# Layer-0 products, gathers and a 1-MB store of the first chunks take other places in a DLRM/CIN kernel

### What does this kernel compute?

```python
e = jnp.stack([tbl_0[ids[:, 0]], ..., tbl_38[ids[:, 38]]], axis=1)      # 512 x 39 x 16
h = x = e
for i, (W, b) in enumerate(zip(Ws, bs)):                                # 3 layers of 128
    z = jnp.einsum('bfd,bgd->bfgd', x, h)
    cur = relu(jnp.einsum('bfgd,fgl->bld', z, W.reshape(F0, Fk, L)) + b[None, :, None])
    if i != n - 1:
        h, direct = cur[:, :L // 2], cur[:, L // 2:]
    else:
        direct = cur
    outs.append(direct)
z = jnp.concatenate(outs, axis=1).sum(-1)
h = relu(concatenate([z, dense_ctx], 1) @ W_top1 + b_top1)
y = relu(h @ W_top2 + b_top2) @ W_top3
```

### What was edited?

On SyncE's queue the store of the tower's 1-MB partial sum (`pre_dram`) goes behind the first chunks' loads, and the loads of `xrep` stand in another order. VectorE makes the four layer-0 products of chunk 1, behind layer 1 of chunk 0, in place of GpSimd, and GpSimd makes two subtractions of chunk 0's layer 2 (`rest_b`) in place of VectorE. TensorE runs chunk 1's layer 0 ahead of chunk 0's layer 2 in place of in its middle. GpSimd's gathers, subtractions and products of the first pair, the places of the layer-0 products of chunks 2 and 3 on VectorE and the casts on ScalarE that go with them, are put in another order.

```diff
 # SyncE
-            sp.wait_ge(pre_left, TOP // P)
-            sp.dma_start(pre_dram.ap(), xr1[0]).then_inc(pre_stored, 16)
             store_x(0, 0)
             stored_x(0, 0)
             load_first_x0()
-            load_xrep(0, 0, range(3))
+            load_xrep(0, 0, range(NG1 - 1))
             store_x(0, 1)
-            load_xrep(0, 0, range(3, NG1))
+            load_xrep(0, 0, range(NG1 - 1, NG1))
             stored_x(0, 1)
             load_x0(0, 1)
             store_x(1, 0)
+            sp.wait_ge(pre_left, TOP // P)
+            sp.dma_start(pre_dram.ap(), xr1[0]).then_inc(pre_stored, 16)
...
                     if first and q == 0:
+                        load_xrep(0, 1, range(1, DOUBLE))
                         sp.wait_ge(pre_stored, 16)
                         sp.sem_inc(copies_begun, 1)
-                        load_xrep(0, 1, early)
+                        load_xrep(0, 1, range(1))
...
-                    if first:
-                        load_xrep(1, 0, range(1))
...
-                    load_xrep(i1, q1, range(1, DOUBLE) if first else early)
+                    load_xrep(i1, q1, early)
 # GpSimd
                     if start:
+                        begin_gather(1, 1)
+                        gather(1, range(4))
                         rest_b(1, 0, 1)
-                        begin_gather(1, 1)
-                        gather(1, range(NG))
+                        gather(1, range(4, NG))
                         make_rows(2, 0)
-                        pool.wait_ge(x0_loaded, 2 * ((1 + T0) * 16))
-                        for k in range(K0):
-                            product0(pool, k, z_second[k])
                         begin_gather(2, 0)
-                        gather(0, range(NG))
+                        gather(0, range(7))
+                        rest_b(2, 0, 1)
+                        rest_b(2, 0, 3)
+                        gather(0, range(7, NG))
                         make_rows(2, 1)
+                        rest0(pool, 2, 0)
+                        rest0(pool, 2, 1)
+                        product(2, 2)
+                        product(2, 3)
                         rest_b(1, 1, 1)
-                        rest0(pool, 2, 0)
-                        product(2, 2)
-                        rest0(pool, 2, 1)
-                        product(2, 3)
                         rest0(pool, 2, 2)
                         rest0(pool, 2, 3)
                         continue
                     if known(c, 1):
-                        rest_b(2, 1, 1)
                         rest0(pool, 3, 0)
                         product(3, 2)
+                        rest_b(2, 1, 1)
+                        rest0(pool, 3, 1)
                         rest_b(2, 1, 3)
-                        rest0(pool, 3, 1)
                     else:
                         if gathers:
                             begin_gather(i + 1 + q, 1 - q)
-                            gather(1 - q, range(0, 3))
+                            gather(1 - q, range(0, 2))
                         rest_b(1, c, 1)
                         if gathers:
-                            gather(1 - q, range(3, NG))
+                            gather(1 - q, range(2, NG))
 # VectorE
-                    in_1 = {1: second_products} if known(c, 1) else None
-                    in_2 = None
-                    if known(c, 0):
-                        in_2 = {2: lambda: rest_b(2, 0, 1), 4: lambda: rest_b(2, 0, 3)}
-                    elif known(c, 1):
-                        in_2 = {1: next_products}
+                    in_1 = {0: third_products} if known(c, 1) else None
+                    in_2 = {0: next_products} if known(c, 1) else None
...
-                    if not known(c, 0):
+                    if known(c, 0):
+                        dve.wait_ge(x0_loaded, 2 * ((1 + T0) * 16))
+                        for k in range(K0):
+                            product0(dve, k, z_second[k])
+                    else:
 # TensorE
                     if first and q == 0:
-                        second = next(banks)
-                        def second_layer0():
-                            pe.wait_ge(direct01_ready, 1)
-                            float_layer0(1, z_second, second)
-                        layer12(2, 0, (direct01_ready, 2), second_layer0)
+                        pe.wait_ge(direct01_ready, 1)
+                        float_layer0(1, z_second, next(banks))
+                        layer12(2, 0, (direct01_ready, 2))
                         continue
 # ScalarE, layer 1 and layer 2
-                            if g == 1:
+                            if g == 0:
                                 split0(2, 0)
                                 split0(2, 1)
-                            elif g >= 3:
-                                split0(2, g - 1)
+                            elif g in (2, 3):
+                                split0(2, g)
...
-                        if g == 2 and not start and not (last and q == 1):
+                        if g == 2 and not (last and q == 1):
                             layer0(c + 1, 1 - q)
-                        if g == 1 and known(c, 1):
-                            split0(3, 0)
-                        if g in (1, 4) and not last and not start:
+                        if known(c, 1):
+                            if g == 0:
+                                split0(3, 0)
+                                split0(3, 1)
+                            elif g == 3:
+                                split0(3, 2)
+                        elif g in (1, 4) and not last and not start:
                             split0(c + 2, 1 + g // 4)
-                    if start:
-                        layer0(1, 1)
```

More of the change, by code:

```diff
@@ L565, in group_rest @@
                                   ALU.subtract).then_inc(lo_made, 1)
-            def rest_b(layer, c, g):
-                dve.wait_ge(hib_made, pool_group(layer, c, g) + 1)
-                dve.tensor_tensor(hlb[:, 1], zb[:], hlb[:, 0].bitcast(F32), ALU.subtract).then_inc(lob_made, 1)
             def stage(layer, c, q, loaded=None, extra=None):
@@ L643, in next_products @@
                     def next_products():
-                        if not known(c, 0):
-                            dve.wait_ge(lo0_made, c * K0)
+                        dve.wait_ge(lo0_made, c * K0)
                         dve.wait_ge(x0_loaded, (c + 3) * ((1 + T0) * 16))
@@ L649, in next_products, with third_products @@
                         product0(dve, 1, z0[:, 1])
-                    def second_products():
+                    def third_products():
                         dve.wait_ge(x0_loaded, 3 * ((1 + T0) * 16))
@@ L722, in layer0, with layer12 @@
                     mm.then_inc(hl0_free, 1)
-            def layer12(layer, c, bank_read, between=None):
+            def layer12(layer, c, bank_read):
                 w, wf = ((w1_sb, w1f_sb), (w2_sb, w2f_sb))[layer - 1]
@@ L751, in layer12 @@
                 for g in range(NG1):
-                    if between is not None and g == 3:
-                        between()
                     if g == (NG1 - 1 if layer == 1 else 3):
```

### What did one profiled run look like?

One profiled execution on the slowest core, in us unless ns is written; L12 is line 12 of the kernel. 1 busy time (PEld: TensorE's weight loads), 2 busy tenths in 40 slices (PEclk: granted clock), 3 DMA queues, 4 the chain that ended last, 5 costly groups with the idle time before them and its releaser, 6 DMA issues.

```text
span 645.0 us, 7694 instructions
## 1 busy us (share of the span) xinstructions
PE 610.6 (95%) x1956; PEld 371.2 (58%) x1956; DVE 564.2 (87%) x509; ACT 296.8 (46%) x343; POOL 452.5 (70%) x312
## 2 busy tenths in 40 slices
PE   4388979899999999999999999999999999999998
PEld 1134546456665656666566656566666666665553
DVE  0357897899999899999999999999999999989882
ACT  1223254445545463636455454546364554544433
POOL 6758865598969888887879798887878772902120
PEclk9989899799999999999999999999999999999999
DMA  7799496676989969796979899796979697846600
GB/s 234 197 233 248 124 227 193 159 211 151 238 207 211 236 166 246 171 240 160 250 156 243 204 210 238 181 248 153 244 167 245 163 239 190 214 113 173 153 1 0
DMA packets 100937, 123.15 MB, mean 191 GB/s; under 512 B 41453, under 2 KB 44514, under 8 KB 100666
## 3 DMA queue, kind: packets, MB, share of 16 engines
q1 hardware_dynamic: 95802, 121.69, 75.3%
q0 software_dynamic: 5120, 1.29, 1.7%
HBM read 119.95 MB, written 2.98 MB: 191 GB/s over the span
## 4 chain that ended last, share of the span: by engine, by line
PE 76%; DVE 9%; SPq 5%; DMA 4%; issue 4%; ACT 2%; POOL 1%; DVEq 0%; POOLq 0%; ACTq 0%
PE acc L760 35%; PE acc L734 28%; PE acc L719 7%; DVE zf L536 3%; SPq L354 3%; DMA xb<-xT 2%; DVE z L262 2%; PE acc L701 2%; DVE zs L536 2%; SPq L332 2%; POOL emb L439 1%; DVE hl L564 1%; PE zs L848 1%; ACT h L866 1%; PE zs L793 1%
## 5 line engine op out<-in xcount | busy, mean ns | idle before, releaser
L734 PE MATMUL acc<-hl,w_sb 128*128 128x512 f32 x640 | 239.5, 496 | 0.5 <-ACT hl L896 0.5
L536 DVE TENSOR_TENSOR zf<-xrep,h 128x1024 f32<-128x1024 f32 x160 | 194.2, 1214 | 21.4 <-ACT h L866 21.3
L896 ACT CAST hl<-zs 128x1024 fp32r<-128x1024 f32 x112 | 113.6, 1014 | 173.0 <-DVE zs L536 129.8
L460 POOL TENSOR_TENSOR hlb<-zb,hlb 128x1024 fp32r<-128x1024 f32 x46 | 111.4, 2421 | 100.3 <-ACT hlb L889 99.8
L734 PEld LDWEIGHTS acc<-hl,w_sb 128*128 128x128 f32 x640 | 122.3, 192 | 95.1 <-issue 63.6
L760 PE MATMUL acc<-zf,w2f_sb 128*128 128x512 f32 x320 | 153.6, 602 | 6.0 <-DVE zf L536 5.9
L760 PE MATMUL acc<-zf,w1f_sb 128*128 128x512 f32 x320 | 153.0, 601 | 6.2 <-DVE zf L536 6.2
L439 POOL DMA_INDIRECT emb<-table,rows_sb x130 | 130.9, 1007 | 36.1 <-issue 35.3
L564 DVE TENSOR_TENSOR hl<-zs,hl 128x1024 fp32r<-128x1024 f32 x112 | 136.7, 1220 | 10.9 <-ACT hl L896 10.4
L270 POOL TENSOR_TENSOR hl<-z,hl 117x1024 fp32r<-117x1024 f32 (+1 forms) x56 | 120.5, 2153 | 24.9 <-ACT hl L878 24.9
L536 DVE TENSOR_TENSOR zs<-xrep,h 128x1024 f32<-128x1024 f32 x112 | 136.9, 1222 | 0.0
(11 more groups left out here) (55 smaller groups left out, 219.3 us busy)
## 6 DMA issues: line engine op xcount, KB each, us to landing
xrep<-xT SPq DMA_DIRECT2D x304, 256.0 KB, 6.2
xb<-xT SPq DMA_DIRECT2D x105, 234.0 KB
xrep<-xT SPq DMA_DIRECT2D x32, 128.0 KB
xa<-xT SPq DMA_DIRECT2D x16, 234.0 KB
emb<-table,rows_sb POOLq DMA_INDIRECT x130
xT<-emb SPq DMA_DIRECT2D x16, 72.0 KB, 2.3
pre_dram<-xrep SPq DMA_DIRECT2D x1, 1024.0 KB, 4.1
xrep<-pre_dram SPq DMA_DIRECT2D x1, 1024.0 KB, 10.1
```

Of the source, the lines that this page charges most:

```text
L460: pool.tensor_tensor(hlb[:, 1], zb[:], hlb[:, 0].bitcast(F32), ALU.subtract).then_inc(lob_made, 1)
L536: dve.tensor_tensor(dst, in0, h_of[layer][:].unsqueeze(1).to_broadcast([P, H, CN]), ALU.mult).then_inc(made, 1)
L734: mm = pe.matmul(bank[:], w[:, part_w, g, u, :], parts[:, part_z, u, :], start=False, stop=(stop and u == H - 1))
L896: act.copy(hl[:, made[0] % HL_RING, 0], zs[:, made[0] % 2]).then_inc(hi_made, 1)
```

### What were the times without the change?

| | |
|---|---|
| time, median of 3 runs | 646.55 us (643.91 to 647.83) |
| profiled execution: time, span | 646.83 us, 645.0 us |
| busy: TensorE, VectorE, GpSimd, ScalarE | 610.6, 564.2, 452.5, 296.8 us |
| chain of waits by engine | TensorE 76%, VectorE 9% |
| TensorE busy in 60-70, 90-100, 110-120 us | 7.24, 6.52, 7.07 of 10 us |
| TensorE busy in 200-280 us (VectorE) | 79.73 (76.74) of 80 us |
| granted clock in 50-60, 60-70, 90-100, 120-160, 160-280 us | 1.00, 0.83, 0.83, 0.92, 1.00 |

### What happened to the run time?

Change in run time: -1.4%.

The changed kernel takes 636.76 us (636.04 to 637.38, 4 runs) against 646.46 us: ratio 0.9857, 95% interval 0.9831 to 0.9883: faster by 9.7 us by the medians, by 1.4% (9.2 us) by the ratio. The profiled execution took 636.42 us, its span is 634.6 us (before 645.0).

The account below looks back on a forecast made before the run. TensorE, busy 79.73 of 80 us in the steady stretch, was taken as the bound, with time lost in the first chunks. Sum: 646.5 - 6.5 (TensorE's waits) - 1.5 (store) = 638.5 us, range 634.5 to 643.

Parts of the forecast that it names:

- the store: Start, SyncE's queue: xa's load takes 3.78 us on the chain; moving the 1-MB store behind the loads wins 1.5 us.
- From the end of chunk 0's layer 1 to group 2 (the third of five) of chunk 1's layer 1: TensorE's stretch of 34.2 us with 25.7 of work: 8.5 us lost, of which the change wins 6.5.
- VectorE's four products: Ahead of chunk 0's layer 2: chunk 1's layer-0 products, about 4 us, fill VectorE's idle 3.80 us.
- VectorE's waits for ScalarE: Chunk 0's layer 2: they go as two subtractions move to GpSimd, behind seven gathers, just in time; no separate size.
- The pair of products for chunk 3: Moved one group earlier, with the same VectorE work ahead of group 2: brings nothing.
- The pair for chunk 2: Took 4.52 us against GpSimd; one group earlier, it still holds TensorE for some 2 us.
- The rival forecast: Chunk 1's rows or GpSimd's subtractions late, both chunk 1 layers wait: over 8 us lost, 651 us; slower by over 1%: 0.05.
- That a lead lasts to the end: Steady stretch: TensorE is busy 79.73 of 80 us, so a lead won in the first chunks should last.

### Why was the prediction right, and where its sum was not?

The time was forecast at 638.5 us, 8 us under the kernel before, and came out at 636.76, 9.7 under. The main cause is the one the forecast rested on: in the first two chunks TensorE stood idle for about 3 us three times (2.76, 3.48 and 3.13 us, each for VectorE's products), and ran its next matmuls at a lower granted clock (0.85 to 0.98 over 20-us stretches from 60 to 140 us, after the change 1.00). The change cut that idle time from 9.4 to 3.5 us. In the two traces TensorE reaches chunk 3's layer 0 11.3 us sooner: 1.3 from the start, 5.9 of idle time, and 4.1 of matmul time (6.4 us less behind the gaps, where the clock was low, and some 2.3 more in short stops). That the sum came so near is in part luck: 1.5 us were counted for the store and do not show in the time, and a move that was put at nothing brought 3.5 us of the 11.3.

- **From the end of chunk 0's layer 1 to group 2 (the third of five) of chunk 1's layer 1** the forecast counted 34.2 us of time, 25.7 of work and 6.5 to win. It counted 4 of the faster matmuls in the first two groups where the timeline has 6, so the work is some 26.1 us. The stretch went from 34.2 to 28.7 us, 5.5 won. VectorE's four products did fit its 3.8 idle us (they took 4.0), and TensorE did chunk 1's layer 0 while h2, which layer 2 multiplies, was made. With TensorE's layer 0 alone put back in the middle of layer 2, a gap of 3.46 us came back, and the kernel took 640.24 us, 3.0 over by the ratios. With all of chunk 0's part put back it took 638.94 us, 2.3 over. Both intervals overlap that of the changed kernel, so these two rest on the traces more than on the times.
- **VectorE's waits for ScalarE** in chunk 0's layer 2 were to go, with GpSimd's subtractions just in time. One was not: VectorE had waited 3.51 us for ScalarE's cast, and now waits 3.08 us for GpSimd's subtraction, which starts 4 us late behind seven gathers. TensorE then stood for 0.27 and 0.82 us.
- **The pair of products for chunk 3**, which VectorE makes within chunk 1's layer 2, was to bring nothing by its move, since VectorE does the same work ahead of group 2 either way. This is the step that failed. The pair's 4.52 us held 2.2 us of standing while GpSimd's subtraction ran. One group earlier the pair is over (at 106.23 us) before that subtraction starts (at 111.10), and takes 2.36. From the end of chunk 1's layer 1 TensorE gained another 1.8 us up to group 2 of layer 2 and 1.7 behind it, where the slow clock had been. The two durations, 4.5 beside GpSimd and 2.35 alone, were both among the rows read; the forecast priced the move by the list of VectorE and not by who runs beside it. With chunk 1's order put back on VectorE, GpSimd and ScalarE the pairs took 4.52 us again, TensorE stood 3.1 us in each layer, and the kernel took 641.2 us, 4.0 over the changed one: the larger part, not the nothing to 2 us that the forecast leaves for it.
- **The pair for chunk 2** was to hold TensorE for some 2 us still. TensorE's idle time there is under 0.7 us (0.27 and 0.39), for the same reason.
- **The store** was to bring 1.5 us. In the two traces the first load comes 1.3 us sooner without it. With the store put back at the head the kernel took 636.93 us, as good as the same; the interval, some 2 us to either side, does not rule the 1.5 us out. In the traces the lead was not kept: 0.84 us of it were left at chunk 3, and none at the end.
- **The rival forecast**, GpSimd's subtractions late and TensorE waiting for more than 8 us, did not come: TensorE waited for one of them 0.27 us. It is a real danger, though. With VectorE's products one group later and GpSimd's list as changed, TensorE waited 3.00 and 2.62 us for those subtractions and the kernel took 644.89 us. With the products as changed and GpSimd's list as before, ScalarE's cast stood behind a late product of GpSimd, TensorE waited 3.56 us, and it took 642.1 us. In both the pairs took 2.35 to 2.37 us. So the shorter pair alone does not bring chunk 1's gain: it cuts TensorE's wait for VectorE from 3.12 to 0.93 us, but the lists of VectorE, ScalarE and GpSimd, which each engine runs in order, have to fit each other. In each of the three ways tried to put them out of step, TensorE stood for about 3 us again and ran slow behind it.
- **That a lead lasts to the end** held nearly. Putting back the store, chunk 1's order and chunk 0's part delays chunk 3's layer 0 in the traces by 0.84, 5.76 and 4.56 us, together 11.2 of the 11.3; in the times they cost 0.1, 4.0 and 2.3 us, 6.4 of 9.2 (by ratios). In the changed kernel's profile 1.6 us are lost near 457 us, where VectorE waits 2.18 us for a load of layer 0's rows; its chain of waits, which now runs 41% through GpSimd, leads there through gathers, a store and loads. With the store or chunk 1's order put back VectorE waited 0.28 and 0.20 us at the same chunk. That such waits take back the missing part is read from single executions; no run isolated it, so it stays open.
- **What no run put back alone** are the order of the `xrep` loads and one move that is not of the first chunks: in every later pair a subtraction of GpSimd now stands behind two gathers and not three. The traces show no gain there. From chunk 3's layer 0 to the end of the span the kernel before took 495.9 us, the changed one 496.7, and the six kernels with something put back 495.0 to 497.0. The lead is made in the first chunks.

### What carries over to other kernels?

When in-order engines feed one another, price a move by what runs beside it on the other engines, not by the count of instructions ahead of it: the same pair of products took 4.5 or 2.36 us. Move the matching pieces of all lists together, since each half that was tried alone brought the gap back from another engine. And a lead won at the start is only worth what the steady loop lets through; here the loads of each chunk's rows seem to be its next limit.

### What was not expected of the hardware?

A like idle stretch was followed by either clock. Ahead of the first layer 1 TensorE stands 2.76 us in both of these kernels, and the same four float matmuls then took 2.46 us with chunk 1's order put back (the granted clock is 0.50 in 45 to 47 us), 1.96 us with only GpSimd's list put back (it is 1.00 throughout):

```profile
42.99 2.46 PE L752 MATMUL acc<-zf,w1f_sb 128*128 128x512 f32 x4 [2.76 <-DVE zf L535]
```

```profile
44.28 1.96 PE L752 MATMUL acc<-zf,w1f_sb 128*128 128x512 f32 x4 [2.76 <-DVE zf L535]
```

In the eight profiles TensorE stands for 2.62 to 3.56 us 18 times between the first layer 1 and chunk 3's layer 0. Slow matmuls followed 16 times; the two exceptions are the row above and a 2.76 us stretch with chunk 0's part put back. Behind the stretches under 1 us there were none. VectorE's products that take one operand from PSUM (`zf`, `zs`) kept to 1.2 us beside GpSimd's subtractions (1.20 and 1.21 us at 92.61 and 93.74 in the trace after, beside one at 91.96); those that stretched had both operands in SBUF: the products of layer 0 (3.39 us) and a former subtraction of VectorE (2.12 us at 70.12 in the trace before, 1.23 when alone).
